# A decoder layer in periods: cross scores moved to the front, router rows turned in mid-period

## The chip, the core and the metric

The kernel runs on one core of a Trainium2 chip. Its engines work side by side and meet through semaphores: PE (TensorE) multiplies matrices and transposes by multiplying with an identity, VectorE (DVE) and ScalarE (ACT) work on 128 rows at a time, POOL (GpSimd) does small arithmetic and indirect DMAs, and SP (SyncE) issues the other DMAs. The metric is the device time of one run in microseconds (us), lower is better. Three runs of the kernel before took 2146.79, 2151.51 and 2153.34.

## The reference

One post-norm decoder layer for x of shape 4 x 512 x 256, in float32, with 16 heads of 64:

```python
# self attention: only the 51 largest of 512 scores in each row count
dots = jnp.einsum('bhid,bhjd->bhij', q, k) * scale
topk_vals, _ = jax.lax.top_k(dots, max(1, int(0.1 * n)))
dots = jnp.where(dots >= topk_vals[..., -1:], dots, mask_value)
out = einsum(softmax(dots), relu(v))          # then W_out and a bias
x = layernorm(x + out)
# cross attention to a context of 4 x 512 x 192, plain softmax, 16 heads
x = layernorm(x + softmax(q @ k.T / 8) @ v @ w_o + b_o)
# eight experts, the best two by a softmax router, their weights renormalised
expert_outputs = einsum(silu(gate) * up, down_proj)
x = layernorm(x + sum(expert_outputs * routed))
```

## The kernel before

**Groups and periods.** Two heads make a pair of 128 columns; 4 batches with 8 pairs make 32 pairs for each attention, and a pair is worked off in two groups of two query tiles each, so 64 self groups and 64 cross groups. The program is a loop over periods p. In period p every engine has its part of several groups: self scores of group p, the cuts that search for the 51st largest score for group p - 1, the second search for p - 2, masking, transposing and weighing for p - 3 and p - 4, and the whole of cross group c = p - 25. So periods 0 to 24 are self-only, 25 to 63 are fully fused (the last self work ends at 67), and 67 to 88 are cross-only. In odd periods the next self pair is projected (q, k, v), and in even ones from 26 on the next cross pair. In periods 36 to 39, 42 to 45, 52 to 55, 58 to 61 (and later) PE also makes one output tile (`L765`, sixteen matmul records), VectorE adds it to the residual and, after four, normalises the rows. Behind the periods come 39 pages of expert work.

**What sets the order.** No scheduler: each engine's row is the code as written in its loop body, and waits on semaphores tie the rows together. In PE's row a period runs: verdict sums of the search (`ok_ps`, `L698`); first half of the self scores (`self_scores(p, 0)`); transposes of the cross group before (`turn_cross`); weighing of the self values (`weigh_values`, `L599`, into `os_ps`); the spreading of the inverse sums (`spread_inverse`, `L609`); first half of the cross scores (`L585`, tile `sc`); and so on. Self and cross scores share the two banks `sc`; ScalarE copies self scores out (`s_sb`, `L863`) before cross scores may be written, and its exponentials (`px_sb`, `L894`) read cross scores before self scores may be written.

**Names.** Scores are made of a high and a low part of queries and keys: ScalarE rounds `qx_high`, `kx_high` (`L1009`, `L1007`) from the projection's bank, VectorE makes `qx_low`, `kx_low` (`L1145`, `L1150`) from what is left; `qs_*` and `ks_*` are the same for self attention. `neg_max` (`L1140`) is VectorE's row maximum of cross scores, which ScalarE's exponentials need. `rows_ok` (`L1111`, `L1112`) is VectorE's reading of the verdict sums, after which it branches to an exact search or goes on to mask (`ps_sb`, `L1131`); PE's weighing waits for it too, since the sums lie in its bank. The second search is `next_below` (`L1082` to `L1093`), then `pick`.

**V projection.** `project_v` makes a 512 x 128 value block in four chunks; each is the sum over two parts of the input, 128 and 128 rows for x, but 128 and 64 rows for the context (192 wide).

**Router.** The normalised rows of three batches are stored and loaded again, sorted, into `xk` (`load_sorted`, on SP). For batch b, `turn_rows` (PE, `L661`, into the banks `pt`) transposes them, `copy_x2` (ScalarE, `L913`) copies the result and `find_logits` (PE, `L669`) multiplies with the gate weights. FREE is period 73, SORT is 78. From period 79 VectorE works the routing off, one step a half period, until POOL can scatter the rows into pages (`L496`) from period 84 on. `x_pages` and part of `y_rows` are first filled with zeros (the blanks), four large DMAs that SP issues in period 74.

Of the kernel before, what the change touches and what calls it, by code (L numbers as in the profile page):

```python
# [15 lines left out]
P = 128  # L16
# [7 lines left out]
def decoder_kernel(nc, xT, x, ctxT, w_self, wo_self, bo_self, w_cross, wo_cross, bo_cross,  # L24
# [8 lines left out]
    NT = T // P  # L33
# [42 lines left out]
    with ExitStack() as ctx:  # L76
# [255 lines left out]
        def _(sp):  # L332
# [31 lines left out]
            for p in range(-1, LAST + GROUPS):  # L364
# [32 lines left out]
                if p == FREE + 1:  # L397

                    sp.wait_ge(page_consts, 6)
                    for third in range(3):  # L400
# [3 lines left out]
                    for b in range(B - 2):  # L404
                        load_sorted(b)
# [25 lines left out]
        def _(pool):  # L431
# [68 lines left out]
            for p in range(LAST + GROUPS):  # L500
# [28 lines left out]
                if p == SORT + 6:  # L529
# [35 lines left out]
        def _(pe):  # L565
# [5 lines left out]
            def project_v(w, in0, in1, rows):  # L571

                for c in range(NT):
                    tok = slice(c * P, (c + 1) * P)
                    nc.tensor.matmul(bank_a[:, tok], in0[:, tok], w[:, 2, 0, :], start=True, stop=False)  # L575
                    last = nc.tensor.matmul(bank_a[:, tok], in1[:, tok], w[0:rows, 2, 1, :], start=False, stop=True)  # L576
                return last
# [113 lines left out]
            for p in range(-1, LAST + GROUPS):  # L691
# [13 lines left out]
                if weigh is not None:  # L705
                    for h in range(2):
                        pe.wait_ge(turned_s[h], 2 * (weigh + 1))
                    pe.wait_ge(vs_copied, weigh // 2 + 1)
                    after(pe, ok_read, 2 * upto(p - 2, NG))
                    if weigh % 2 == 0:  # L710
                        after(pe, os_ready, weigh // 2)
                    weigh_values(os_ps, vs_sb[:, weigh // 2 % 3], ps_T, weigh % 2).then_inc(pvs_done, 1)
# [15 lines left out]
                cross_scores(p, 0)  # L728
# [39 lines left out]
                turn_cross(p, 2 * c)  # L768
                b = turning(p)
# [37 lines left out]
                b = p - SORT + 2  # L807
                if 0 <= b < B - 1:

                    pe.wait_ge(moe_loaded[b], 16)  # L810
                    for h in range(2):
                        pe.wait_ge(turned_s[h], 2 * NG)
                        after(pe, turned_x[h], upto(2 * c + 1, 2 * NG))
                    turn_rows(b, pt)
# [43 lines left out]
        def _(act):  # L858
# [61 lines left out]
            for p in range(-1, LAST + GROUPS):  # L920
# [34 lines left out]
                if p == SORT + 1:  # L955
# [622 lines left out]
```

## Time and profile before

| | before |
|---|---|
| three runs, us | 2146.79, 2151.51, 2153.34 |
| profiled execution, us | 2148.26 |
| its span, us | 2146.5 |
| PE busy | 1618.2 (75%) |
| PE weight loads busy | 1082.1 (50%) |
| VectorE busy | 1478.6 (69%) |
| ScalarE busy | 1510.5 (70%) |
| POOL busy | 325.1 (15%) |

The span runs from the first to the last instruction of the profiled execution; its own time has a little around it. Busy is time in which an engine executes; waiting for a semaphore, branching and issuing DMAs is not busy. Matmuls of this float32 kernel have two records each. The stages lie, by the timeline, at about 0 to 500 (self-only), 500 to 1560 (fused), 1560 to 1640 (the last self groups, with one exact search of 15 us), 1640 to 1962 (cross-only) and 1962 to 2147 (pages).

### The profile page before, as it was taken

How to read it: one execution, taken by the hardware profiler on the slowest of the kernel's cores; microseconds unless marked ns; L12 is line 12 of the kernel's file. 1: busy time of each engine (PE TensorE's matmuls, PEld its weight loads, DVE VectorE, ACT ScalarE, POOL GpSimd, SP SyncE). 2: the span in 40 equal slices, each digit the busy share in tenths (PEclk: the TensorE clock that was granted, in tenths of full speed). 3: DMA queues.
4: the chain of work that ended last, by engine and by line, in shares of the span. 5: the costliest groups of instructions: out<-in, count | busy, mean ns of one | idle time of the engine just before them, and what ended most of it. 6: DMA issues, size and time to landing. Idle time of an engine off the chain costs nothing.

```text
span 2146.5 us, 36160 instructions
## 1 busy us (share of the span) xinstructions
PE 1618.2 (75%) x9826; PEld 1082.1 (50%) x9826; DVE 1478.6 (69%) x3704; ACT 1510.5 (70%) x3759; POOL 325.1 (15%) x1060
## 2 busy tenths in 40 slices
PE   3655655767787788788788887887769888888992
PEld 2433433444555455555555555555445556546892
DVE  3878988888887877768788877787773323352525
ACT  5878887878888888778788888776844333353671
POOL 1112121111111111111111111111200000031106
PEclk8777877879989999989899999898878898899996
DMA  3000000000000000100100001000000024211334
GB/s 101 14 11 8 25 10 9 16 19 19 18 27 17 18 14 16 31 16 16 33 16 19 16 16 33 14 16 18 9 9 13 18 71 153 84 57 32 95 92 130
DMA packets 58276, 72.44 MB, mean 34 GB/s; under 512 B 6288, under 2 KB 51088, under 8 KB 57744
## 3 DMA queue, kind: packets, MB, share of 16 engines
q1 hardware_dynamic: 54928, 61.11, 9.2%
q0 software_dynamic: 3072, 8.39, 1.3%
q8 instruction: 83, 1.36, 0.3%
q14 instruction: 193, 1.58, 0.3%
HBM read 50.47 MB, written 19.01 MB: 32 GB/s over the span
## 4 chain that ended last, share of the span: by engine, by line
PE 38%; issue 27%; DVE 23%; ACT 6%; POOL 3%; DVEq 2%; DMA 1%; POOLq 0%; SPq 0%; ACTq 0%
PE sc L585 6%; PE os_ps L599 6%; PE pt L591 5%; PE bank_b L765 4%; DVE next L1093 4%; PE ox_ps L599 3%; DVE below L1082 3%; DVE neg_max L1140 3%; DVE ps_sb L1131 2%; PE sc L839 2%; PE bank_a L576 2%; PE bank_a L575 2%; POOL y_pick L548 1%; DVE below L1090 1%; PE bank_a L609 1%
## 5 line engine op out<-in xcount | busy, mean ns | idle before, releaser
L871 ACT ACTIVATE side_unused<-s_sb,neg_cut 128x512 bf16<-128x512 f32 x512 | 366.2, 736 | 0.2 <-POOL neg_cut L470 0.2
L894 ACT ACTIVATE px_sb<-sc,neg_max 128x512 f32<-128x512 f32 x256 | 174.4, 692 | 193.2 <-DVE neg_max L1140 193.2
L1140 DVE TENSOR_REDUCE neg_max<-sc 128x1 f32<-128x512 f32 x256 | 164.4, 683 | 208.2 <-PE sc L585 208.0
L1131 DVE SCALAR_TENSOR_TENSOR ps_sb<-s_sb,found,ps_sb 128x512 f32<-128x512 f32 x256 | 181.4, 745 | 120.9 <-issue 87.7
L863 ACT ACTIVATE s_sb<-sc 128x512 f32<-128x512 f32 x256 | 150.9, 601 | 138.6 <-PE sc L585 138.5
L591 PE MATMUL pt<-ident,ps_sb 128*128 128x128 f32 x1024 | 152.5, 293 | 97.8 <-ACT px_T L906 51.0
L599 PE MATMUL os_ps<-ps_T,vs_sb 128*64 128x256 f32 x1024 | 183.4, 520 | 35.4 <-DVE rows_ok L1112 35.4
L875 ACT ACTIVATE side<-s_sb,neg_cut 128x512 bf16<-128x512 f32 x256 | 183.8, 727 | 22.1 <-POOL neg_cut L454 22.0
L591 PEld LDWEIGHTS pt<-ident,ps_sb 128*128 128x128 f32 x1024 | 117.4, 148 | 157.3 <-issue 92.3
L906 ACT COPY px_T<-pt 128x512 f32<-128x512 f32 x256 | 139.6, 600 | 78.2 <-PE pt L591 76.7
L591 PE MATMUL pt<-ident,px_sb 128*128 128x128 f32 x1024 | 168.0, 313 | 25.9 <-ACT px_sb L894 24.6
L450 POOL TENSOR_SCALAR p_tmp<-sides 128x4 f32<-128x4 f32 x128 | 35.6, 278 | 930.8 <-ACT side_unused L871 930.8
L884 ACT ACTIVATE ps_sb<-s_sb,neg_top 128x512 f32<-128x512 f32 x256 | 172.2, 733 | 0.0
L591 PEld LDWEIGHTS pt<-ident,px_sb 128*128 128x128 f32 x1024 | 131.1, 159 | 80.6 <-ACT px_sb L894 40.6
L1090 DVE MATCH_REPLACE8 below<-next,below 128x512 f32<-128x512 f32 x256 | 170.9, 674 | 0.0
L1073 DVE MAX8 top<-s_sb 128x8 f32<-128x512 f32 x256 | 164.1, 681 | 9.2 <-ACT s_sb L863 6.4
L698 PE MATMUL os_ps<-row_ok,ones_col 128*1 128x4 f32 x128 | 12.3, 167 | 209.3 <-POOL row_ok L484 208.7
L1082 DVE SCALAR_TENSOR_TENSOR below<-side,s_sb 128x512 f32<-128x512 bf16 x256 | 164.9, 681 | 0.0
L1087 DVE MAX8 next<-below 128x8 f32<-128x512 f32 x256 | 164.0, 682 | 0.0
L1093 DVE MAX8 next<-below 128x8 f32<-128x512 f32 x256 | 163.3, 678 | 0.0
L599 PEld LDWEIGHTS os_ps<-ps_T,vs_sb 128*64 128x64 f32 x1024 | 96.2, 189 | 113.0 <-issue 102.3
L900 ACT COPY ps_T<-pt 128x512 f32<-128x512 f32 x256 | 137.2, 596 | 3.5 <-PE pt L591 3.5
(228 smaller groups left out, 3476.1 us busy)
## 6 DMA issues: line engine op xcount, KB each, us to landing
ws_pair<-w_self SPq DMA_DIRECT2D x96, 128.0 KB, 2.1
wx_pair<-w_cross SPq DMA_DIRECT2D x96, 128.0 KB, 2.0
x_pages<-blank SPq DMA_DIRECT2D x3, 1664.0 KB, 12.4
x_page<-x_pages SPq DMA_DIRECT2D x39, 128.0 KB, 2.1
y_rows<-y_page SPq DMA_DIRECT2D x39, 128.0 KB, 1.7
w_gu<-w_gate_up SPq DMA_DIRECT2D x8, 512.0 KB, 4.7
x_T<-xT SPq DMA_DIRECT2D x4, 512.0 KB, 4.0
x_res<-x SPq DMA_DIRECT2D x4, 512.0 KB, 3.9
```

The source lines that it names most:

```text
L591: last = nc.tensor.transpose(bank[:, c * P:(c + 1) * P], probs_tile[:, c * P:(c + 1) * P], ident[:])
L599: last = nc.tensor.matmul(bank[h * DH:(h + 1) * DH, half * 2 * P:(half + 1) * 2 * P], v[:, c, h * DH:(h + 1) * DH], tiles[:, h, c, :], sta ...
L871: ins = nc.scalar.activation(side_unused[:, i, :], s_sb[:, j, i, :], ACT.Sign, bias=neg_cut[:, j, c, i:i + 1], scale=1.0, accum_out=sides[ ...
L875: ins = nc.scalar.activation(side[:, j % 2, i, :], s_sb[:, j, i, :], ACT.Sign, bias=neg_cut[:, j, c, i:i + 1], scale=1.0, accum_out=sides[ ...
L884: nc.scalar.activation(ps_sb[:, i, :], s_sb[:, g % RING, i, :], ACT.Exp, bias=neg_top[:, g % RING, i:i + 1], scale=1.0).then_inc(exp_ready, 1)
L894: nc.scalar.activation(px_sb[:, k, :], sc[h][:], ACT.Exp, bias=neg_max[:, k:k + 1], scale=1.0, accum_out=sumx[:, pair % 2, at:at + 1]).the ...
L1073: nc.vector.max(top8[:, g % RING, i, :], s_sb[:, g % RING, i, :]).then_inc(top_ready, 1)
L1082: nc.vector.scalar_tensor_tensor(out=below[:, i % 2, :], in0=side[:, j % 2, i, :], scalar=-CUT, in1=s_sb[:, j, i, :], op0=ALU.mult, op1=AL ...
L1090: nc.vector.match_replace(below[:, i % 2, :], next16[:, i, 0:8], below[:, i % 2, :], TAKEN).then_inc(below_step, 1)
L1093: nc.vector.max(next16[:, i, 8:16], below[:, i % 2, :]).then_inc(below_step, 1)
L1131: nc.vector.scalar_tensor_tensor(out=ps_sb[:, i, :], in0=s_sb[:, g % RING, i, :], scalar=found[:, g % RING, 1, i:i + 1], in1=ps_sb[:, i, : ...
L1140: nc.vector.tensor_reduce(neg_max[:, k:k + 1], sc[h][:], AX.X, ALU.max, negate=True).then_inc(max_ready, 1)
```

## The change

PE: the first half of the cross scores moves ahead of the two spreads and of the weighing of self values. `project_v` goes through the four chunks with the first part of the input and then through the four with the second, in place of both parts chunk by chunk, and opens the bank once. ScalarE: `kx_high` moves ahead of the second pair of cross exponentials, and `qx_high` ahead of the last two counts. VectorE: the low part of the self queries moves behind the second search's second half. The router rows of batches 0 to 2 are turned one period later but in mid-period, with the logits at the end of the same period; all routing steps and the scatter follow one period later. SP loads the first two groups of sorted rows ahead of the blanks.

```diff
@@ SP, period 74
                     sp.wait_ge(page_consts, 6)
+                    for b in range(B - 2):
+                        load_sorted(b)
                     for third in range(3):
...
                     sp.dma_start(y_rows[EARLY_PAGES * PAGE:, :]...
-                    for b in range(B - 2):
-                        load_sorted(b)
@@ POOL
-                if p == SORT + 6:
+                if p == SORT + 7:
@@ PE, project_v
-                for c in range(NT):
-                    tok = slice(c * P, (c + 1) * P)
-                    nc.tensor.matmul(bank_a[:, tok], in0[:, tok], w[:, 2, 0, :], start=True, stop=False)
-                    last = nc.tensor.matmul(bank_a[:, tok], in1[:, tok], w[0:rows, 2, 1, :], start=False, stop=True)
+                for part, source in enumerate((in0, in1)):
+                    for c in range(NT):
+                        tok = slice(c * P, (c + 1) * P)
+                        last = nc.tensor.matmul(bank_a[:, tok], source[:, tok], w[0:(P, rows)[part], 2, part, :], start=(part == 0 and c == 0), stop=(part == 1 and c == NT - 1))
@@ PE, the period's row
-                if 0 <= p - SORT + 1 < B - 1:
-                    find_logits(p - SORT + 1)
                 turn_cross(p, 2 * c - 1)
-                if p == SORT + 3:
+                if p == SORT + 4:
                     count_places(0, 0, EARLY)
+                cross_scores(p, 0)
+                n = spread_self(p)
...
+                n = spread_cross(p)
...
                 if weigh is not None:
...
-                n = spread_self(p)
...
-                n = spread_cross(p)
...
-                cross_scores(p, 0)
                 turn_self(p, 0)
...
                 turn_cross(p, 2 * c)
+                b = p - SORT + 1
+                if 0 <= b < B - 1:
+
+                    pe.wait_ge(moe_loaded[b], 16)
+                    for h in range(2):
+                        pe.wait_ge(turned_s[h], 2 * NG)
+                        after(pe, turned_x[h], upto(2 * c + 1, 2 * NG))
+                    turn_rows(b, pt)
...
-                b = p - SORT + 2
+                b = p - SORT + 1
                 if 0 <= b < B - 1:
-
-                    pe.wait_ge(moe_loaded[b], 16)
...
-                    turn_rows(b, pt)
+                    find_logits(b)
@@ ScalarE
                 if crossing is not None:
                     copy_turned_cross(2 * crossing)
+                b = p - SORT + 1
+                if 0 <= b < B - 1:
+                    copy_x2(b, pt)
...
+                if k is not None:
+
+                    act.wait_ge(kx_proj, k + 1)
+                    after(act, sx_ready, TP * k)
+                    nc.scalar.mul(kx_high[:], bank_b[:], SCALE["cross"]).then_inc(kx_high_ready, 1)
                 if crossing is not None:
                     exp_cross(2 * crossing + 1, 0)
                     exp_cross(2 * crossing + 1, 1)
                 if old is not None:
                     copy_turned_self(old, 2)
                     copy_turned_self(old, 3)
+                if k is not None:
+
+                    act.wait_ge(qx_proj, k + 1)
+                    nc.scalar.copy(qx_high[:], bank_a[:]).then_inc(qx_high_ready, 1)
...
-                b = p - SORT + 2
-                if 0 <= b < B - 1:
-                    copy_x2(b, pt)
@@ VectorE
+                if low is not None:
+                    next_below(low, 2)
                 if m is not None:
                     rest_of_q(bank_a, qs_low, qs_high, qks_ready, qs_high_ready, m + 1)
                 if low is not None:
-                    next_below(low, 2)
                     pick(low)
```

Three places, as the built programs have them. PE at the start of an odd fused period, before (`qs`, `ks` are self scores, `qx`, `kx` cross scores, `px_sb` and `ps_sb` the cross and self probabilities):

```order
L698 MATMUL os_ps<-row_ok,ones_col 1x4
L585 MATMUL sc<-ks_high,qs_low 128x512 x2
L585 MATMUL sc<-ks_low,qs_high 128x512 x2
L585 MATMUL sc<-ks_high,qs_high 128x512 x2
L591 MATMUL pt<-ident,px_sb 128x128 x8
L599 MATMUL os_ps<-ps_T,vs_sb 64x256 x8
L609 MATMUL bank_b<-ident,invs 64x128 x8
L609 MATMUL bank_a<-ident,invx 64x128 x8
L585 MATMUL sc<-kx_high,qx_low 128x512 x2
L585 MATMUL sc<-kx_low,qx_high 128x512 x2
L585 MATMUL sc<-kx_high,qx_high 128x512 x2
L591 MATMUL pt<-ident,ps_sb 128x128 x8
```

and the same place now:

```order
L698 MATMUL os_ps<-row_ok,ones_col 1x4
L585 MATMUL sc<-ks_high,qs_low 128x512 x2
L585 MATMUL sc<-ks_low,qs_high 128x512 x2
L585 MATMUL sc<-ks_high,qs_high 128x512 x2
L591 MATMUL pt<-ident,px_sb 128x128 x8
L585 MATMUL sc<-kx_high,qx_low 128x512 x2
L585 MATMUL sc<-kx_low,qx_high 128x512 x2
L585 MATMUL sc<-kx_high,qx_high 128x512 x2
L609 MATMUL bank_b<-ident,invs 64x128 x8
L609 MATMUL bank_a<-ident,invx 64x128 x8
L599 MATMUL os_ps<-ps_T,vs_sb 64x256 x8
L591 MATMUL pt<-ident,ps_sb 128x128 x8
```

The six cross score matmuls went from behind the weighing and the spreads to directly behind the transposes, and the weighing went last. ScalarE at the end of an even fused period, before (`side` are the counts of the last cut):

```order
L906 COPY px_T<-pt 128x4x128 x2
L875 ACTIVATE side,sides<-s_sb,neg_cut 128x512 x2
L894 ACTIVATE px_sb,sumx<-sc,neg_max 128x512 x2
L900 COPY ps_T<-pt 128x4x128 x2
L875 ACTIVATE side,sides<-s_sb,neg_cut 128x512 x2
L1007 ACTIVATE kx_high<-bank_b 128x512
L1009 CAST qx_high<-bank_a 128x512
L884 ACTIVATE ps_sb<-s_sb,neg_top 128x512 x2
```

and now:

```order
L907 COPY px_T<-pt 128x4x128 x2
L876 ACTIVATE side,sides<-s_sb,neg_cut 128x512 x2
L1002 ACTIVATE kx_high<-bank_b 128x512
L895 ACTIVATE px_sb,sumx<-sc,neg_max 128x512 x2
L901 COPY ps_T<-pt 128x4x128 x2
L1012 CAST qx_high<-bank_a 128x512
L876 ACTIVATE side,sides<-s_sb,neg_cut 128x512 x2
L885 ACTIVATE ps_sb<-s_sb,neg_top 128x512 x2
```

The two high parts stand earlier by five and two instructions. PE around the first group of router rows, before, at the end of period 76 and the start of 77:

```order
L568 MATMUL bank_a<-x_T,wx_pair 128x512
L569 MATMUL bank_a<-x_T,wx_pair 128x512
L661 MATMUL pt<-ident,xk 128x128 x8
L669 MATMUL os_ps<-gw,x_T 128x8 x8
L591 MATMUL pt<-ident,px_sb 128x128 x8
L609 MATMUL bank_a<-ident,invx 64x128 x8
```

and now, in the second half of period 77:

```order
L763 MATMUL bank_b<-wo_x,ox_T 128x256 x8
L591 MATMUL pt<-ident,px_sb 128x128 x8
L661 MATMUL pt<-ident,xk 128x128 x8
L585 MATMUL sc<-kx_high,qx_low 128x512 x2
L585 MATMUL sc<-kx_low,qx_high 128x512 x2
L585 MATMUL sc<-kx_high,qx_high 128x512 x2
L669 MATMUL os_ps<-gw,x_T 128x8 x8
L591 MATMUL pt<-ident,px_sb 128x128 x8
```

Between the turning of the rows and their logits stands now a half of the cross scores, where nothing stood before.

## Rows read from the trace of the kernel before

**Rows 1.** Busy time by stretch, the fused and the cross-only stage (counts in brackets)
```profile
core 0: us, PE busy (x) PEld busy (x) DVE busy (x) ACT busy (x) POOL busy (x), PEclk, DMA share, GB/s
500.00:1560.00 1060.00, 852.40 (x5331) 556.53 (x5330) 834.10 (x2024) 862.22 (x2197) 155.52 (x595) 0.91 0.07 19
...
1640.00:1962.00 322.00, 274.87 (x1541) 178.52 (x1540) 109.73 (x261) 133.07 (x305) 31.44 (x33) 0.88 0.21 70
```

**Rows 2.** Waits of VectorE, 500 to 1560: us in total, times, longest
```profile
DVE neg_max L1140 <- PE sc L585: 58.6, 36, 6.9
DVE kx_low L1150 <- ACT kx_high L1007: 53.8, 20, 4.8
```

**Rows 3.** Waits of ScalarE, 500 to 1560
```profile
ACT px_sb L894 <- DVE neg_max L1140: 90.4, 39, 5.4
ACT s_sb L863 <- PE sc L585: 87.0, 36, 5.7
```

**Rows 4.** Timeline of VectorE, periods 50 and 51: start, us, [idle before]
```profile
1192.78 0.69 DVE L1150 SCALAR_TENSOR_TENSOR kx_low<-bank_b,kx_high 128x512 fp32r<-128x512 f32 x1 [2.58 <-ACT kx_high L1007]
...
1194.12 0.14 DVE L1112 TENSOR_REDUCE rows_ok<-os_ps 1x1 int32<-1x4 f32 x1
...
1199.03 1.29 DVE L1140 TENSOR_REDUCE neg_max<-sc 128x1 f32<-128x512 f32 x2 [0.77 <-PE sc L585]
```

**Rows 5.** Timeline of ScalarE, the same place
```profile
1188.44 0.69 ACT L894 ACTIVATE px_sb<-sc,neg_max 128x512 f32<-128x512 f32 x1 [0.90 <-DVE neg_max L1140]
...
1192.14 0.60 ACT L1007 ACTIVATE kx_high<-bank_b 128x512 fp32r<-128x512 f32 x1
...
1194.89 0.62 ACT L863 ACTIVATE s_sb<-sc 128x512 f32<-128x512 f32 x1
```

**Rows 6.** Timeline of PE, the same place
```profile
1190.92 1.09 PE L591 MATMUL pt<-ident,px_sb 128*128 128x128 f32 x8
1194.40 1.95 PE L599 MATMUL os_ps<-ps_T,vs_sb 128*64 128x256 f32 x16 [2.39 <-DVE rows_ok L1112]
1196.15 1.07 PE L609 MATMUL bank_b<-ident,invs 128*64 128x128 f32 x16
```

**Rows 7.** Timeline of ScalarE, period 53, behind an output tile
```profile
1259.79 0.60 ACT L863 ACTIVATE s_sb<-sc 128x512 f32<-128x512 f32 x1 [4.33 <-PE sc L585]
```

**Rows 8.** Timeline of PE, period 31
```profile
653.23 3.68 PE L599 MATMUL os_ps<-ps_T,vs_sb 128*64 128x256 f32 x16 [2.05 <-DVE rows_ok L1112]
```

**Rows 9.** Timeline of PE, a V projection of the context
```profile
1746.21 0.49 PE L575 MATMUL bank_a<-wx_pair,ctx_T 128*128 128x128 f32 x2
1746.63 0.48 PE L576 MATMUL bank_a<-wx_pair,ctx_T 64*128 64x128 f32 x2
```

**Rows 10.** Timeline of PE, a V projection of x
```profile
1210.67 0.39 PE L575 MATMUL bank_a<-ws_pair,x_T 128*128 128x128 f32 x2
1210.89 0.39 PE L576 MATMUL bank_a<-ws_pair,x_T 128*128 128x128 f32 x2
```

**Rows 11.** Waits of PE, 1640 to 1962
```profile
PE pt L591 <- ACT px_sb L894: 21.3, 11, 3.6
PE bank_a L609 <- DVE invx L1390: 10.9, 8, 2.4
PE os_ps L669 <- ACT x_T L913: 8.8, 3, 6.2
PE pt L661 <- DMA xk<-x_rows: 4.0, 1, 4.0
```

**Rows 12.** Timeline of PE, the router logits of period 78
```profile
1814.95 3.58 PE L669 MATMUL os_ps<-gw,x_T 128*128 128x8 f32 x16 [6.22 <-ACT x_T L913]
```

**Rows 13.** Busy time and granted clock about that place
```profile
1811.00:1832.00 21.00, 17.05 (x69) 12.28 (x70) 3.94 (x8) 5.61 (x13) 0.00 (x0) 0.52 0.21 70
```

**Rows 14.** Timeline of POOL, the last of 24 scattering issues
```profile
1938.22 0.96 POOL L496 DMA_INDIRECT x_pages<-xk,slot_i  x1 [0.31 <-issue]
```

**Rows 15.** Timeline of PE, the first page turned
```profile
1970.37 0.38 PE L685 MATMUL pt<-ident,x_page 128*128 128x128 f32 x2
```

**Rows 16.** Waits of VectorE, 60 to 500
```profile
DVE qs_low L1145 <- ACT qs_high L974: 3.9, 5, 1.5
```

More of the change, by code:

```diff
@@ L699, in _ @@
                 self_scores(p, 0)
-                if 0 <= p - SORT + 1 < B - 1:
-                    find_logits(p - SORT + 1)
                 turn_cross(p, 2 * c - 1)
-                if p == SORT + 3:
+                if p == SORT + 4:
                     count_places(0, 0, EARLY)
[L705 to L712, printed above, removed]
+                cross_scores(p, 0)
                 n = spread_self(p)
@@ L727, in _ @@
                     spread_inverse(bank_a, invx[:, n % 2]).then_inc(invx_spread, 1)
-                cross_scores(p, 0)
+                if weigh is not None:
+                    for h in range(2):
+                        pe.wait_ge(turned_s[h], 2 * (weigh + 1))
+                    pe.wait_ge(vs_copied, weigh // 2 + 1)
+                    after(pe, ok_read, 2 * upto(p - 2, NG))
+                    if weigh % 2 == 0:
+                        after(pe, os_ready, weigh // 2)
+                    weigh_values(os_ps, vs_sb[:, weigh // 2 % 3], ps_T, weigh % 2).then_inc(pvs_done, 1)
                 turn_self(p, 0)
@@ L768, in _ @@
                 turn_cross(p, 2 * c)
+                b = p - SORT + 1
+                if 0 <= b < B - 1:
+                    pe.wait_ge(moe_loaded[b], 16)
+                    for h in range(2):
+                        pe.wait_ge(turned_s[h], 2 * NG)
+                        after(pe, turned_x[h], upto(2 * c + 1, 2 * NG))
+                    turn_rows(b, pt)
                 b = turning(p)
@@ L806, in _ @@
                     project(bank_a, wx_pair, 0, x1_T[:, 0, :], x1_T[:, 1, :], P).then_inc(qx_proj, 1)
-                b = p - SORT + 2
+                b = p - SORT + 1
                 if 0 <= b < B - 1:
-                    pe.wait_ge(moe_loaded[b], 16)
-                    for h in range(2):
-                        pe.wait_ge(turned_s[h], 2 * NG)
-                        after(pe, turned_x[h], upto(2 * c + 1, 2 * NG))
-                    turn_rows(b, pt)
+                    find_logits(b)
                 if p in (DRAIN + 1, DRAIN + 2):
@@ L954, in _ @@
                     exp_cross(2 * crossing, 1)
-                if p == SORT + 1:
+                if p == SORT + 2:
                     route_exp(0, 0, EARLY)
@@ L1002, in _ @@
                     count(cut, 2, 3)
-                if k is not None:
-                    act.wait_ge(kx_proj, k + 1)
-                    after(act, sx_ready, TP * k)
-                    nc.scalar.mul(kx_high[:], bank_b[:], SCALE["cross"]).then_inc(kx_high_ready, 1)
-                    act.wait_ge(qx_proj, k + 1)
-                    nc.scalar.copy(qx_high[:], bank_a[:]).then_inc(qx_high_ready, 1)
                 if soon is not None:
@@ L1401, in _ @@
                     maxima(2 * crossing)
-                if p == SORT + 1:
+                if p == SORT + 2:
                     centre(0, 0, EARLY)
-                if p == SORT + 2:
+                if p == SORT + 3:
                     rank_ties(0, EARLY)
-                if p == SORT + 3:
+                if p == SORT + 4:
                     split_choices(0, EARLY)
-                if p == SORT + 4:
+                if p == SORT + 5:
                     count_rows(0, 0, EARLY)
-                if p == SORT + 5:
+                if p == SORT + 6:
                     find_offsets(0)
                     list_experts(0)
-                if p == SORT + 6:
+                if p == SORT + 7:
                     weigh_choices(0, EARLY)
@@ L1441, in _ @@
                     maxima(2 * crossing + 1)
-                if p == SORT + 1:
+                if p == SORT + 2:
                     find_best(0, 0, EARLY)
-                if p == SORT + 2:
+                if p == SORT + 3:
                     choose(0, 0, EARLY)
-                if p == SORT + 3:
+                if p == SORT + 4:
                     sum_tiles(0, 0, EARLY)
-                if p == SORT + 4:
+                if p == SORT + 5:
                     find_bases(0)
-                if p == SORT + 5:
+                if p == SORT + 6:
                     place_rows(0, 0, EARLY)
```

## The prediction, made before the changed kernel ran

> **What bounds the kernel now.** I read the busy time by stage first, then who waited for whom in each stage, then single periods on each engine, and last the matmuls of one projection. The reader is to see two different stages. In the fused stage (500 to 1560 us, periods 25 to about 64) no engine is full: PE, VectorE and ScalarE are busy 80, 79 and 81% of 1060 us [rows 1], so it is a loop of waits between them. VectorE waits 58.6 us for cross scores and 53.8 us, 2.58 at a time, for the high part of the cross keys [rows 2]; ScalarE waits 90.4 us for maxima and 87.0 us for self scores [rows 3]. In the cross-only stage (1640 to 1962) PE is busy 85% and the others under 42% [rows 1]: there each microsecond taken off PE's row is one off the span, and idle PE is charged in full.
>
> **The change part by part.** The sum goes against the profiled execution, 2148.3 us (span 2146.5 and 1.8 around it); the median of the three runs is 2151.5, so this execution is 0.1% below it.
>
> Cross keys and queries first on ScalarE. Today VectorE is done with its row at 1190.2 and starts kx_low at 1192.78 [rows 4], since kx_high stands last: between the exponentials (1188.44) and kx_high (1192.14) [rows 5] lie three pairs (exponentials, turned copies, counts), 3.70 us or 1.23 a pair. In the new order kx_high (0.60) stands ahead of the exponentials, where ScalarE waits 0.90 anyway [rows 5]; qx_high follows two pairs, at about 1188.4 + 2.5 = 1190.9 instead of 1192.6. So qx_low starts near 1191.5, 1.9 earlier, and what follows on VectorE with it (rows_ok at 1194.12 [rows 4], the check, masks, tops). The two counts that come later are read a period later: no cost.
>
> Cross scores ahead of spreads and value weighing. PE now sits idle 2.39 for rows_ok, then weighs (1.95), spreads two inverses (1.07 each), and only then makes the scores [rows 6]; VectorE's maxima wait 0.77 for them [rows 4]. Put in front, the scores wait for another thing: ScalarE's second copy of the period's self scores, which ends at 1194.89 + 0.62 = 1195.5 [rows 5], or 1194.9 with kx_high out of its way. The 0.77 goes; late next is PE itself, whose weighing, spreads and turning now all follow that copy, while before they followed rows_ok at 1194.26. So PE comes out about 0.65 later at everything behind, in odd periods; in even ones the shorter V projection (below) pays for it.
>
> What it is worth depends on the pair of periods. There are 19 pairs. In 11 no output tile is made: VectorE could be 1.9 + 0.77 earlier, ScalarE, which is nearly as full, about 2.1; bounds 0 and 2.7, taken 2.1 with the clock up. In 8 pairs an output tile stands between weighing and self scores, and ScalarE already waits 4.33 there for PE [rows 7]; the 0.65 is then paid on the path, and the maxima give about 0.8 back: bounds 0.8 either way, taken 0.
>
> Against it stands PE's clock. In one such period PE idled 2.05, and the weighing behind it took 3.68 [rows 8] instead of 1.95 [rows 6]: the lower of the two levels, 1.2 instead of 2.4 GHz, costs 1.7. Ten of the nineteen odd periods and most even ones pay this already. With the scores in front PE is idle from the end of its transposes (1190.92 + 1.09 = 1192.0 [rows 6]) to 1194.9, 2.9 instead of 2.39, and in even periods, by the same copies, about 2 where it had none (an estimate). If the other half of the odd periods pay 1.6 too, the 11 pairs give 2.1 - 0.8 = 1.3 on the mean, 14 us, and the 8 pairs nothing: fused stage -14. Bounds: -36 (2.7 x 11 + 0.8 x 8) and +8 (nothing in the 11, 0.8 lost in the 8, and 2 for starts that newly fall).
>
> The Trainium skill, "TensorE: Matmul & The Clock Gate", section "HAM oscillation — how this bites in real kernels", states that a PE left idle between bursts of matmuls falls back to half rate and begins the next burst slow, each time; by it alone all 38 starts of fused periods would pay 1.7, 65 us in place of some 42 that 25 of them pay now, and that eats the 23 of the 11 pairs: 2148 - 46 = 2102. The trace shows both outcomes, a full-rate start after 2.39 [rows 6] and a slow one after 2.05 [rows 8], so it bears the rule out for some waits and not for all. It is rival (a) below, and driven to its end rival (c).
>
> V projection in two passes. For the cross context the eight matmuls alternate between 128 and 64 partitions of weights, and start 0.42 apart (1746.21, 1746.63) [rows 9]; the same eight with 128 partitions throughout start 0.22 apart (1210.67, 1210.89) [rows 10]. So a change of height costs 0.20. Alternating, it is paid eight times: 8 x 0.42 = 3.3. With four tall then four short it is paid twice: 8 x 0.22 + 2 x 0.20 = 2.2. That is 1.2 a projection. Ten lie in the cross-only stage, all on PE's path: 12, and up to 22 where the slow ones among them (four run at the lower level) leave it sooner for being denser; taken 17. The nineteen in the fused stage are in the sum above; the self projection has no such change of height and gains nothing.
>
> Scores ahead of the spread in cross-only periods. PE waits 10.9 us, eight times, for the inverse [rows 11]; now the scores stand there and wait for qx_low alone, which is 0.6 earlier. I take 0.65 off each of six to eight: -4 (bounds 0, -5).
>
> Router rows. PE waits 8.8 and 4.0 us in three places for the copied rows and for their DMA [rows 11], 6.22 in one [rows 12]: there ScalarE's copy hangs behind an exponential that VectorE delays with a normalisation. Turned in mid-period, with logits at its end, the copy is covered by PE's next scores. Of the 12.8 waited, three waits of about 0.9 for the pt bank stay (an estimate; the transposes write the banks that ScalarE still copies from), and about 1 for the exponential that the normalisation still delays. On the other side the logits fill a wait for exponentials (21.3 in 11 [rows 11], taken 1.6) in two of three, and one set of logits takes 1.8 instead of 3.58 [rows 12] at full clock: 12.8 - 2.7 - 1.0 + 3.2 + 1.8 = 14 (bounds 10 and 16). PE runs at a clock of 0.52 for 21 us about these waits [rows 13], ten of which full speed would give back; what is not counted yet is the turning, scores and weighing in it, about 5, and with 3 for other slow stretches I take 8, bounds 4 and 13.
>
> Loading the sorted rows before the blanks takes SP's queue past four large blank writes; the rows are wanted later than before, so nothing waits, and the third group's load is still issued behind the queries' projection but wanted eight microseconds of PE work later. The routing steps come one period later. Their end is the scatter: 24 issues to 1938.22 + 0.96 [rows 14], and the first page is turned at 1970.37 [rows 15]; one period later (10 to 15) it still fits. Cross-only stage -43 (17 + 4 + 14 + 8), bounds -29 and -56.
>
> Low query part behind the second search. In the self-only stage VectorE waits 3.9 us for qs_high [rows 16]; the second search now covers it. PE's V projection waits for it instead, but PE next waits for the verdict of the pick anyway, which comes later. That is -3 (bounds 0, -4).
>
> Sum: 2148.3 - 14 - 43 - 3 = 2088; with all lower bounds 2148 + 8 - 29 - 0 = 2127, with all upper ones 2148.3 - 36 - 56 - 4 = 2052.
>
> **The rivals.**
> (a) The fused stage gives nothing: what VectorE no longer waits, ScalarE and PE do. For it: ScalarE's 87.0 us for self scores [rows 3], which lie behind PE's longer serial run. Against: the 2.58 is plainly ScalarE's order. 2148 - 43 - 3 = 2102.
> (b) The clock stays up throughout and all waits go: for it, [rows 6] shows a full-rate start after 2.39; against, [rows 8]. 2148 - 36 - 56 - 4 = 2052.
> (c) Slower: the wait for the self copies puts every start of a fused period at 1.2 GHz. There scores (1.0), two spreads (2.1) and weighing (1.95) would take 5 us more in an odd period, scores and weighing 3 in an even one, less about 2.2 paid now: 5.8 a pair, 110 in 19 pairs, of which ScalarE and VectorE hide perhaps half. It decides once the fused stage pays more than the 46 won elsewhere, 1.2 a period. About 2148 + 60 - 46 = 2162. Against: in [rows 8] the fall costs one weighing, 1.7, and not the whole run.
> (d) The reorder does not do what it says: the self copies come as late as rows_ok did, the moved rows wait where they stand, and only the 12 of the V projection is left, 2136, or nothing.
>
> **How the numbers follow.** Forecast 0.45, (a) 0.27, (b) 0.15, (c) 0.07, (d) 0.06. A measurement of this kernel can tell 0.3%, 6 us, from no change. Faster: the first three, and two thirds of (d): 0.91. Within 0.3%: 0.02. Slower: 0.07. The range, 2052 to 2130, takes in the bounds and leaves out (c) and part of (d).
>
> **What would show it.** In the profile after: kx_low's wait gone from VectorE's waits and qx_low waiting under 0.7; the maxima's waits in the fused stage under 20 us; PE's longest waits there for self copies, 2 to 3 at a time. V projections of 2.2 at full clock. No wait for the router rows or their copies over 1.5, the cross-only stage (1640 to 1962 now) near 280. Wrong would be: ScalarE's wait for self scores above 87.0 with the fused stage no shorter, or a mean PE clock in it below today's 0.91 [rows 1]; or pages that wait for the scatter.

## The result, and the profile after

The changed kernel takes 2096.2 us in the median of four runs (2093.0 to 2099.4), the kernel before 2151.9 on the same chip: a ratio of 0.9745, interval 0.9720 to 0.9771. The forecast was 2088, 8 us away, and its sign and size of gain held. Its parts did not: the experiments below show that several of its terms were off by 20 to 75 us each and that these misses cancel.

The stages, from the starts of ScalarE's first copy of self scores in periods 0, 25 and 63 and of its first cross exponentials in the groups of periods 64 and 65, and from the end of the last cross exponential (us, each from its profiled execution):

| stage | before | after | change |
|---|---|---|---|
| up to the first copy | 23.6 | 25.3 | +1.7 |
| self-only, periods 0 to 25 | 479.3 | 488.4 | +9.1 |
| fused, periods 25 to 63 | 1028.0 | 1024.3 | -3.7 |
| 63 to 65 | 66.4 | 59.1 | -7.3 |
| cross-only, from 65 | 365.2 | 316.7 | -48.5 |
| pages | 184.0 | 183.9 | -0.1 |

A stage figure, here and in the experiments, is that of one profiled execution, and the one of the kernel before took 2148.3, 10 to 12 less than its medians in the experiments, so that gains by stage come out some 10 us smaller in all than gains by ratio (the profiled executions of the runs "A, V and R" and "Each part where it gained" took 7 and 10 more than their medians).

Busy time by stretch, with the same columns as [rows 1]; the stretches are the fused and the cross-only stage, first of the kernel before:

```profile
503.00:1531.00 1028.00, 830.64 (x5182) 542.68 (x5180) 811.37 (x1967) 835.36 (x2130) 151.20 (x580) 0.92 0.07 20
1597.00:1962.00 365.00, 308.53 (x1774) 200.39 (x1773) 134.07 (x320) 155.34 (x353) 32.25 (x37) 0.88 0.19 63
```

and then of the changed one:

```profile
514.00:1538.00 1024.00, 818.13 (x5180) 539.83 (x5180) 804.38 (x1968) 835.06 (x2130) 134.17 (x580) 0.91 0.07 20
1597.00:1914.00 317.00, 274.52 (x1778) 184.44 (x1777) 133.78 (x320) 156.03 (x355) 32.28 (x37) 0.94 0.22 73
```

In the cross-only stage PE's clock went from 0.88 to 0.94 and its busy time fell by 34. In the fused stage the time is nearly as it was, although PE is busy 12.5 less and the waits have changed hands. VectorE's, 514 to 1538 (us in total, times, longest):

```profile
DVE ps_sb L1134 <- ACT ps_sb L885: 72.0, 43, 3.6
DVE y_sb L1168 <- PE bank_b L763: 59.0, 16, 4.6
DVE neg_max L1143 <- PE sc L585: 29.9, 21, 9.0
DVE qx_low L1148 <- ACT qx_high L1012: 23.9, 19, 2.3
...
DVE kx_low L1153 <- ACT kx_high L1002: 2.3, 4, 0.9
```

The wait for the high keys is gone, 53.8 to 2.3, and that for cross scores halved, 58.6 to 29.9 [rows 2] (49.1 and 54.0 on the fused stage alone, 503 to 1531). In their place stands the output tile, 59.0 instead of 15.3, and in part ScalarE's exponentials, 72.0 and 12.5 more without a name, where 25.6 and 40.4 stood before. ScalarE waits less for maxima, 19.9 against 90.4, and more for self scores, 119.3 against 87.0 [rows 3], and PE waits for ScalarE's copies of self scores; "issue" is a wait whose end the profile does not name:

```profile
ACT s_sb L864 <- PE sc L585: 119.3, 38, 5.7
ACT px_sb L895 <- DVE neg_max L1143: 19.9, 7, 3.9
ACT invs_wide L944 <- PE bank_b L609: 18.2, 16, 1.3
```

```profile
PE sc L585 <- issue: 51.5, 18, 3.2
...
PE sc L585 <- ACT s_sb L864: 46.2, 20, 3.5
```

So the loop of waits was not loosened: what VectorE won was given to PE to wait. Which part won and which lost can't be read from this profile alone, as all of them lie in one loop.

### The profile page after: what moved, and what is told of

It is laid out like the page before. It is cut to its first block, busy times and chain, and to the rows that moved or that the text cites. A ratio compares the mean times of both kernels' runs of the same rounds, so it can differ in the third digit from the quotient of the medians.

```text
span 2097.6 us, 36161 instructions
## 1 busy us (share of the span) xinstructions
PE 1571.9 (75%) x9826; PEld 1076.2 (51%) x9826; DVE 1470.7 (70%) x3704; ACT 1509.9 (72%) x3759; POOL 303.6 (14%) x1060
## 4 chain that ended last, share of the span: by engine, by line
PE 42%; issue 23%; ACT 15%; DVE 13%; POOL 4%; DVEq 1%; DMA 1%; ACTq 0%; POOLq 0%; SPq 0%
PE sc L585 8%; PE pt L591 5%; ACT side_unused L872 5%; PE bank_b L763 5%; PE ox_ps L599 5%; PE os_ps L599 4%; PE bank_a L576 4%; ACT s_sb L864 2%; PE sc L840 2%; ACT side L876 2%; DVE ps_sb L1134 2%; PE bank_b L609 2%; DVE next L1096 2%; DVE below L1085 2%; PE bank_a L609 2%
## 5 line engine op out<-in xcount | busy, mean ns | idle before, releaser
L585 PE MATMUL sc<-kx_high,qx_low 64*128 64x512 f32 x256 | 98.8, 604 | 110.7 <-issue 54.5
L450 POOL TENSOR_SCALAR p_tmp<-sides 128x4 f32<-128x4 f32 x128 | 28.5, 222 | 1031.7 <-ACT side_unused L872 1031.7
L591 PE MATMUL pt<-ident,px_sb 128*128 128x128 f32 x1024 | 151.8, 292 | 23.1 <-ACT px_sb L895 22.9
L591 PEld LDWEIGHTS pt<-ident,px_sb 128*128 128x128 f32 x1024 | 118.0, 148 | 75.2 <-ACT px_sb L895 39.6
L599 PE MATMUL os_ps<-ps_T,vs_sb 128*64 128x256 f32 x1024 | 151.6, 448 | 0.0
L599 PE MATMUL ox_ps<-px_T,vx_sb 128*64 128x256 f32 x1024 | 125.8, 388 | 0.0
```

The costliest lines, as they stand in the source:

```text
L585: ins = nc.tensor.matmul(sc[h][:], queries[rows, cols], keys[rows, :], start=(m == 0), stop=(m == 2))
L591: last = nc.tensor.transpose(bank[:, c * P:(c + 1) * P], probs_tile[:, c * P:(c + 1) * P], ident[:])
L599: last = nc.tensor.matmul(bank[h * DH:(h + 1) * DH, half * 2 * P:(half + 1) * 2 * P], v[:, c, h * DH:(h + 1) * DH], tiles[:, h, c, :], sta ...
```

## The experiments

The change has five parts that can be made apart. I call them A (high keys and queries first on ScalarE), P (PE's scores and spreads ahead of the weighing), V (V projection in two passes), R (router rows, loads and routing) and Q (low query part behind the second search). Ratios are to the kernel before on the same chip, whose median was 2158 to 2161 there.

### All but Q

```
-if low is not None:
-    next_below(low, 2)
 if m is not None:
     rest_of_q(...)
 if low is not None:
+    next_below(low, 2)
     pick(low)
```
(the order of before: rest_of_q first)

> The changed kernel with the low query part back in front of the second search, all else as changed. Theory: the self-only stage lost 10 us by this step (it begins its 25th period at 513.6 instead of 502.8), because PE's V projection waits for the low part, starts late and at the low clock (3.5 instead of 2.0 us) and the verdict of the pick stands behind it on PE. Then the time falls by 7 to 14, to about 2083 to 2089, VectorE's wait for the verdict (15.9 us in that stage) goes back to about 4, and the 25th period begins near 504. Rival: 1.7 us of it is the slower first loads and the rest comes from the two-pass V projection, which the self-only stage has too; then the time falls by 3 at most, to 2093 or more, and the 25th period still begins after 510.

Measured: 2125.1, ratio 0.9840 (0.9820 to 0.9859). The theory held for the self-only stage, which went back to 478.2, with 3.5 of waits for the verdict (15.9 in the changed kernel); but the run is 20 us slower than the changed kernel by the ratios, not faster. So both theories fell: the fused stage grew from 1024.3 to 1061.7. I had not asked what Q does there. The row that answers is VectorE's, 503 to 1564 of this run:

```profile
DVE qs_low L1148 <- ACT qs_high L975: 45.3, 19, 4.0
```

### V alone

```
-for c in range(NT):  (128 partitions of weights, then 64, for each c)
+for part, source in enumerate((in0, in1)):
+    for c in range(NT):
```

> The kernel before with the two-pass V projection alone. Theory of the prediction: ten context projections in the cross-only stage lose 1.2 each and the slow ones more, all on PE's path: 12 to 22 off that stage, 0 to 5 off the fused stage, 2130 to 2139 in all. Rival one: PE's shorter run is given back as a wait (for exponentials, for the inverse), and only half reaches the end: 2143 or more. Rival two: the two passes fill a bank that the self-only stage also uses and cost there: that stage would be longer than 479 by over 2.

Measured: 2117.1, ratio 0.9793 (0.9761 to 0.9825). The cross-only stage gave 29.0 (336.2), the fused stage 7.7, the self-only stage nothing: the theory's mechanism with more than its size, and both rivals fell. The self projections are made in two passes and with one opening of the bank too, so it is not the single opening that pays. The last ten context projections, from the first matmul to what follows them, went from 43.4 to 25.6 us together. That is 17.8, and the stage's busy time shows where most of the excess came from, PE's clock, 0.92 instead of 0.88, and with it PE busy 28.3 less:

```profile
1592.00:1928.00 336.00, 280.26 (x1774) 188.06 (x1773) 133.98 (x320) 155.31 (x353) 32.25 (x37) 0.92 0.21 68
```

### A alone

```
 count(cut, 2, 0); count(cut, 2, 1)
+kx_high
 exp_cross(2 * crossing + 1, 0 and 1); copy_turned_self(old, 2 and 3)
+qx_high
 count(cut, 2, 2); count(cut, 2, 3)
-kx_high; qx_high
```

> The kernel before with the high parts of cross keys and queries moved forward on ScalarE, nothing else. Theory: VectorE's wait of 2.58 for the high keys falls under 0.7, and with the verdict read 1.9 earlier the 11 pairs of periods without an output tile gain 1 to 2 each; the periods that turn rows of x (40 and 56) lose 1 to 3 each, since the high queries now hold up two counts while PE is late with the query projection: 2151 - 16 + 4 = 2139 (2132 to 2146). Rival: without the scores in front VectorE meets the maxima earlier and waits for them instead (0.77 + 1.9): 2148 to 2152.

Measured: 2104.5, ratio 0.9734 (0.9711 to 0.9757), faster than either theory allowed. The fused stage fell by 35.3, the cross-only stage by 6.6. By pairs of periods: from 26 on, the eight and a half without output tile or turning lost 22.6 together, 2.7 each, more than the theory had; the eight with an output tile lost 9.7, where I had expected nothing; the two that turn rows lost 1.8 and did not grow.

### All but P

```
+weigh_values(...)
+spread_inverse(bank_b, ...); spread_inverse(bank_a, ...)
 cross_scores(p, 0)
-spread_inverse(bank_b, ...); spread_inverse(bank_a, ...)
-weigh_values(...)
```

> The changed kernel with PE's order of before in the first half of a period (value weighing, spread inverses, then cross scores), all else as changed. Theory of the prediction: the scores in front remove a wait of 0.77 for maxima and four microseconds in the cross-only stage; without them the time rises by 4 to 12, to 2100 to 2108. Rival: the scores in front make PE wait 2.5 for the second copy of self scores, start 19 odd periods at the low clock and push the output tile later (VectorE's waits for output tiles rose from 15 to 59 us, ScalarE's for self scores from 87 to 119); then weighing first is faster by 5 to 20 in the fused stage, less 4 in the cross-only stage: 2080 to 2095.

Measured: 2031.6, ratio 0.9402 (0.9382 to 0.9422): 3.5% less than the changed kernel by the ratios. The prediction's theory fell, and the rival was right in its sign and too small by about 50. The fused stage is 949.8, so P costs 74.5 of it here.

### A, V and R

> The kernel before with three parts: the two-pass V projection, the high parts forward on ScalarE, the router rows in mid-period; neither PE's new order nor the low query part moved. Theory: the low query part behind the second search is worth 30 to 37 in the fused stage (there its wait for ScalarE's high part stood at the head of VectorE's search, 1.5 to 4 at a time behind an output tile) and costs 5 to 10 in the self-only stage; so this run is 25 to 30 longer than the run with four parts (2031.6): 2055 to 2065, with a fused stage (periods 25 to 63) of 980 to 990 instead of 950. Rival: the 43 that the four parts gained in that stage over the ScalarE move alone come from the V projection freeing PE once ScalarE is ahead; then this run is within 8 of the other, 2024 to 2040, with a fused stage below 960.

Measured: 2052.2, ratio 0.9509 (0.9469 to 0.9550), some 21 above the run with Q as well, and 3 below the theory's range. The theory held in the main: the fused stage is 979.2, so without P, too, Q gives 29.4 there (up to 7 less, as the profiled execution was above its median), while it takes 3.9 in the self-only stage. Rows of this run show how, in period 37 (start, us, [idle before]). VectorE first:

```profile
812.93 0.69 DVE L1148 TENSOR_TENSOR qs_low<-bank_a,qs_high 128x512 fp32r<-128x512 f32 x1 [1.50 <-ACT qs_high L975]
813.54 0.68 DVE L1085 SCALAR_TENSOR_TENSOR below<-side,s_sb 128x512 f32<-128x512 bf16 x1
```

The second search, whose data had long been there, starts 1.5 + 0.6 late, because qs_low stands ahead of it and waits for ScalarE, which waits for PE's output tile. The verdict of the search then comes late, and PE idles and goes on at the lower clock (0.50 from 822 to 825):

```profile
820.95 0.19 PE L698 MATMUL os_ps<-row_ok,ones_col 128*1 128x4 f32 x2 [1.71 <-POOL row_ok L484]
822.04 0.79 PE L585 MATMUL sc<-ks_high,qs_low 64*128 64x512 f32 x2 [0.90 <-DVE ks_low L1153]
...
823.62 1.97 PE L591 MATMUL pt<-ident,px_sb 128*128 128x128 f32 x8
```

In the run with Q (all but P) PE has no idle time ahead of the same verdict and keeps its rate:

```profile
818.16 0.19 PE L698 MATMUL os_ps<-row_ok,ones_col 128*1 128x4 f32 x2
819.25 0.50 PE L585 MATMUL sc<-ks_high,qs_low 64*128 64x512 f32 x2 [0.89 <-DVE ks_low L1153]
...
820.15 1.09 PE L591 MATMUL pt<-ident,px_sb 128*128 128x128 f32 x8
```

### R alone

> The kernel before with the router rows part alone (turned in mid-period, logits at the period's end, loads before the blanks, routing one period later). Theory of the prediction: 14 of waits and 8 of clock off the cross-only stage, none elsewhere: 2159 - 22 = 2137 against this chip's 2159. Rival: V projection (29 off that stage in its run), the ScalarE move (7) and the scores in front (8) leave only 5 of the 48 for it, since they raise the same clock; alone it gives more than 5, up to 25, but what it shares with the others shows as a sum of parts above 48.

Measured: 2132.5, ratio 0.9892 (0.9842 to 0.9941). The cross-only stage gave 17.1 (348.1), the others nothing; by the medians it is 25 in all, so the theory's 22 lies between. The sharing that the rival named shows as well: the parts alone (V 29.0, A 6.6, R 17.1) sum to 52.7, but the run with these three gave 39.8 of the stage (325.4), so some 13 is shared. P alone lengthens the stage by 2.7; with the rest there it gives 8.1, which makes the 48.5 of all five.

### P alone

> The kernel before with PE's new order alone (cross scores, spreads, value weighing in the first half of a period). Theory of the prediction: PE is 0.65 late behind the second copy of the self scores, the wait of 0.77 for maxima goes, the clock takes 0.8 in 11 pairs, the cross-only stage gains 4: within 10 of the kernel before, 2150 to 2170. Rival, from the run without this part (128 faster than before, the changed kernel only 55): PE's weighing, spreads and output tile stand 3 later in every period than behind the verdict, and most of the starts are at the low clock; then the fused stage grows by 40 to 75, 2190 to 2235.

Measured: 2210.4, ratio 1.0240 (1.0195 to 1.0285). The prediction's theory fell and the rival held: the fused stage grew by 67.0 against the profile of before (the medians differ by 53 in all). It grew in every kind of pair: the eight and a half plain ones by 15.2, the two that turn by 5.7, and the eight with an output tile by 45.4, 5.7 each. PE's busy time and clock in that stage of this run, and then in the run with all but P:

```profile
502.00:1597.00 1095.00, 858.44 (x5180) 557.60 (x5180) 805.80 (x1968) 838.74 (x2130) 135.94 (x580) 0.89 0.06 18
```

```profile
511.00:1461.00 950.00, 793.78 (x5185) 526.43 (x5182) 805.20 (x1968) 832.94 (x2130) 140.23 (x580) 0.94 0.07 21
```

The same matmuls kept PE busy for 858.4 here and 830.6 in the kernel before, at a clock of 0.89 and 0.92: 28 of the 67 is the lower clock, the other 39 PE standing still.

### Each part where it gained

```
-cross_scores(p, 0); spread_inverse(bank_b, ...); spread_inverse(bank_a, ...)
+if p >= NG: cross_scores(p, 0)
 weigh_values(...)
+spread_inverse(bank_b, ...); spread_inverse(bank_a, ...)
+if p < NG: cross_scores(p, 0)
...
-if m is not None: rest_of_q(...)    (behind the second search)
+if m is not None and p < SHIFT: rest_of_q(...)     (ahead of it)
+if m is not None and p >= SHIFT: rest_of_q(...)    (behind it)
```

> All parts, each only where it gained: V projection, ScalarE move and router rows as changed; the low query part behind the second search from period 25 on; PE's new order from period 64 on only (scores in front where no self scores are copied any more). Theory: the run without PE's new order (2031.6) less 6 to 8 for the self-only stage, less 8 to 10 for the cross-only stage and period 64: 2012 to 2020. Rival: what the cross-only stage gained by the order was given by the state of the clock that the longer fused stage left behind; then 2022 to 2028.

Measured: 2009.0, ratio 0.9313 (0.9273 to 0.9352), 3 below the theory's range; the rival fell. The stages that were to gain did, by less than expected: self-only 480.9 (485.5 without the restriction of Q), cross-only 319.1 (324.8). The rest of the 22.6 cannot be placed, since the profiled execution took 2019.4.

### The same with a wait ahead of the weighing

```
+if SHIFT <= p < NG:
+    pe.wait_ge(ss_copied, GT * p + 2)
```

> The fastest version so far, with one wait more and no instruction moved: in the fused periods PE's value weighing waits for the second copy of the period's self scores, the wait that the scores in front brought with them. Theory: the price of PE's new order (67 in the fused stage) is this wait and what the clock takes for it, not the order of the three blocks; the copy ends some 2.8 behind the verdict for which the weighing waits now. Then the fused stage (periods 25 to 63) goes from 950 to 1000 or more, the whole to 2060 to 2080. Rival: the order itself costs (weighing and spreads behind the scores hold up the output tile and ScalarE's widened inverses); then a wait alone adds 10 to 25, 2019 to 2035.

Measured: 2129.1, ratio 0.9864 (0.9827 to 0.9902), 120 more, of which 108 lie in the fused stage; the theory's size was too low, by 49 at its upper end. No instruction is moved, so the rival, that the order itself costs, fell, and the wait alone costs more than P did: here the scores come last, and VectorE's wait for them went from 32.0 to 146.1. PE's wait, and VectorE's, 506 to 1564:

```profile
PE os_ps L599 <- ACT s_sb L869: 82.9, 38, 3.4
```

```profile
DVE neg_max L1148 <- PE sc L585: 146.1, 39, 6.4
```

### Scores between weighing and spreads

```
 weigh_values(...)
+if p < NG: cross_scores(p, 0)
 spread_inverse(bank_b, ...); spread_inverse(bank_a, ...)
-if p < NG: cross_scores(p, 0)
```

> The fastest version so far, with the cross scores of the fused periods behind the weighing but ahead of the spreads. Theory: the weighing fills most of the wait for the self copies (it ends 0.7 before the copy does), so only some 0.7 to 1.0 of an odd period is lost in the eight pairs with an output tile and nothing in the others: 0 to 12 longer than 2009, 2009 to 2021. Rival: the spreads behind the scores are what costs (ScalarE waited 30 for widened inverses in the changed kernel, under 1 without the new order): 2035 to 2060.

Measured: 2006.6, ratio 0.9301 (0.9266 to 0.9335), the lowest of all; its interval overlaps that of the version above, so that it is the better one is not shown. The rival fell: spreads behind the scores do no harm. So what costs in P is the wait for the copies ahead of the weighing, not the scores' place ahead of the spreads. The theory's loss in the output-tile pairs is not seen (418.4 against 417.8 for the eight, the latter from the long execution), and the time is 2 below its range. VectorE's wait for cross scores is 15.1 and the clock 0.96, 505 to 1446:

```profile
DVE neg_max L1146 <- PE sc L585: 15.1, 14, 5.2
```

```profile
505.00:1446.00 941.00, 784.43 (x5180) 513.75 (x5178) 806.14 (x1968) 834.83 (x2131) 136.21 (x580) 0.96 0.07 21
```

## Why the prediction came out near, and which steps failed

What the parts gave, us, against what they were priced at:

| part | forecast | fused, measured | other stages, measured |
|---|---|---|---|
| A | -14 with P | -35 alone | cross-only -7 |
| P | in the -14; cross-only -4 | +67 alone, +74 with the rest there | cross-only +3 alone, -8 with the rest there |
| Q | -3, self-only | -29 without P, -37 with it | self-only +4 without P, +10 with it |
| V | -17 | -8 | cross-only -29 |
| R | -14, and -8 for the clock | 0 | cross-only -17 |

These are differences of profiles. By the medians A alone gave 55, V 43 and R 25, and P took 53, where the spans of the profiled executions have 41, 33, 16 and 63.

**Scores in front: the step on PE's start failed, in two ways.** The prediction compared the end of the self copies with rows_ok where it stood before, and found PE 0.65 late, in odd periods; the even ones it took as paid for by the V projection, and the clock it charged to half of the odd starts. The first failure is the comparison. A moves rows_ok forward by itself, so with A there P has to be compared with the kernel with A and without P. There the weighing starts on the verdict, before the copies; with P all three blocks start behind the second copy. PE in period 37 of the run with all but P, whose first self copy starts at 796.83:

```profile
795.38 1.95 PE L599 MATMUL os_ps<-ps_T,vs_sb 128*64 128x256 f32 x16 [0.38 <-DVE rows_ok L1115]
797.13 1.07 PE L609 MATMUL bank_b<-ident,invs 128*64 128x128 f32 x16
...
799.01 0.49 PE L585 MATMUL sc<-kx_high,qx_low 64*128 64x512 f32 x2
...
805.42 0.91 PE L763 MATMUL bank_b<-wo_s,os_T 128*128 128x256 f32 x3
```

and of the changed kernel, whose first self copy starts at 808.55 and whose second is done at 809.73:

```profile
809.93 0.79 PE L585 MATMUL sc<-kx_high,qx_low 64*128 64x512 f32 x2 [3.20 <-issue]
...
811.51 1.92 PE L609 MATMUL bank_b<-ident,invs 128*64 128x128 f32 x16
...
814.14 1.89 PE L599 MATMUL os_ps<-ps_T,vs_sb 128*64 128x256 f32 x16
...
820.58 0.70 PE L763 MATMUL bank_b<-wo_s,os_T 128*128 128x256 f32 x2
```

The output tile starts 8.6 behind the first copy in the one and 12.0 in the other: 3.4 late, not 0.65. The three blocks start 2.8 later against that copy (1.4 behind it instead of 1.4 ahead), the clock takes 1.5 (0.79 for 0.49, 1.92 for 1.07), and some 0.9 comes back from a short wait further on. In the same rows the scores themselves, which were to come earlier, come only 0.8 earlier by the same measure (1.4 behind the copy instead of 2.2). The eight output-tile pairs, priced at 0 with bounds of 0.8, pay 5.7 each.

The second failure is the even periods and the clock, for P alone cost as much (67), in a kernel whose rows_ok stands where the prediction read it. There PE's three blocks start 1.3 later in odd periods, which is what [rows 4] and [rows 5] give while kx_high is still in the way (1195.5 less 1194.26), but also 1.6 later in even ones, in which PE did not idle there before; and they take 1.0 longer in both (means of periods 26 to 61, against the first self copy). Periods 36 and 37 of the kernel before, first copies at 782.61 and 809.22:

```profile
782.54 2.39 PE L599 MATMUL os_ps<-ps_T,vs_sb 128*64 128x256 f32 x16
...
809.31 1.95 PE L599 MATMUL os_ps<-ps_T,vs_sb 128*64 128x256 f32 x16 [2.40 <-DVE rows_ok L1112]
```

and of P alone, first copies at 790.11 and 819.47:

```profile
791.43 0.79 PE L585 MATMUL sc<-kx_high,qx_low 64*128 64x512 f32 x2 [2.10 <-ACT s_sb L863]
...
820.86 0.80 PE L585 MATMUL sc<-kx_high,qx_low 64*128 64x512 f32 x2 [3.68 <-issue]
```

Of the 67, 27.6 lie in even periods (those that turn rows left out). The prediction had named an idle of about 2 for them and put no price on it. Rival (c), at 0.07, came nearest to P's price (60), though by the clock alone, which is 28 of the 67; it did not decide because A and Q, which it did not reprice, gave 64 to 72 back. The prediction's own sign of being wrong appeared: ScalarE's wait for self scores went above 87.0, and the fused stage is only 3.7 shorter, its clock 0.91 where the same stretch had 0.92 before.

In the cross-only stage P's -4 came as -8, but not by its mechanism: with the rest there PE's wait of 9.6 for the inverse was replaced by one of 9.2 for qx_low, and the gain is PE's busy time, 281.9 to 274.5, at a clock of 0.94 instead of 0.92.

Behind the idle 3.20 above the granted clock was 0.50 (809.9 to 811.5), the lower of its two levels. An idle 2.67 went both ways: in period 28 of the changed kernel the scores behind it started slow, at a clock of 0.50, and in period 36 at the full rate:

```profile
585.29 0.80 PE L585 MATMUL sc<-kx_high,qx_low 64*128 64x512 f32 x2 [2.67 <-ACT s_sb L864]
...
783.95 0.50 PE L585 MATMUL sc<-kx_high,qx_low 64*128 64x512 f32 x2 [2.67 <-ACT s_sb L864]
```

The Trainium skill ("TensorE: Matmul & The Clock Gate", section "HAM oscillation — how this bites in real kernels") has a gap between bursts make the next burst start slow. The trace agrees for the 3.20 and the first 2.67 and not for the second, so the length of a gap does not by itself tell what it costs.

**A: the mechanism held, its size was too low.** kx_low's wait went, 2.7 a plain pair were won against 2.1 taken; what was missed is that pairs with an output tile gain too. qx_low was to wait under 0.7; it waits 1.26 on the mean (23.9 in 19), and 0.66 without P (12.6 in 19 in the run with all but P).

**Q: wrong stage, wrong sign.** Priced by its wait in the self-only stage [rows 16], on the ground that PE waits for the verdict anyway. PE does, but the V projection that now waits for qs_low stands ahead of the verdict's matmul, starts at the lower clock (0.54 from 236.7 to 240.1) and is done after the verdict's data. PE at the end of period 11 of the changed kernel; the data (row_ok on POOL) were ready at 238.84:

```profile
236.68 3.53 PE L576 MATMUL bank_a<-ws_pair,x_T 128*128 128x128 f32 x16 [3.66 <-DVE qs_low L1148]
240.14 0.19 PE L698 MATMUL os_ps<-row_ok,ones_col 128*1 128x4 f32 x2
```

That is 1.3 late, and VectorE's rows_ok waits 1.03 for it. The fused stage, where Q pays, was left out of the working altogether.

**V and the clock: right in kind, 29 instead of 17.** A context projection of the cross-only stage now takes 2.17 at the full rate, where 2.2 was forecast instead of 3.3, and the ten together gave 17.8: for the projections themselves the 17 was right. The Trainium skill, "TensorEngine Tiling (Array Packing)", section "Key Properties", says that a change of the array's tiling mode drains TensorE. The 0.20 a change of [rows 9] fits that; that it is a drain, no row shows. What was missed is the clock of the matmuls around them. The 8 for the clock was ascribed to R; the run with V alone raised it from 0.88 to 0.92, R alone to 0.90.

**R: near its term.** 17.1 against 14 and a share of the 8. Of PE's waits for the router rows, 12.8 before, the three for the pt bank that the prediction left remain, and 0.5 (1597 to 1914):

```profile
PE pt L661 <- ACT px_T L907: 2.9, 3, 1.2
...
PE os_ps L669 <- ACT x_T L914: 0.5, 2, 0.3
```

The pages did not wait for the scatter: the last issue is at 1905.12, the first page is turned at 1921.58.

So the total came out near by luck, by cancellation: in the fused stage A, V and Q gave 72 to 80 where A and P together were priced at 14, and P took 67 to 74. The total shows nothing of that. One sum in the prediction is off by itself: the lower bounds of the cross-only terms (12, 0, 10 and 4) make 26, not 29, so the sum with all lower bounds is 2130, not 2127.

## What to carry to other kernels

An instruction that is moved forward in an engine's row takes its wait along: everything behind it now waits for that as well, so compare its release with that of the instruction it overtakes, in every kind of period and in the kernel with all the other parts of the change, not in the kernel before. Look for every stage in which a moved instruction stands, not the one whose wait put you on to it. And when a change of several parts nets little in a stage, take it apart: here one of five parts ate what two others gave. Leaving it out turned 2.6% into 6.0%, and keeping it and Q only where each gained made it 6.9%.

## What the runs showed of the hardware

What I had not expected is how much of a wait of PE comes back as clock: in P alone 28 of 67 us were the same matmuls, slower. The converse, too: the version with scores between weighing and spreads, with PE idle for less of it (157 us instead of 197), runs the fused stage at a granted clock of 0.96, against 0.92 before (503 to 1531), and its matmuls take 46 us less of PE's time there (784.4 instead of 830.6). V has its share in this: with V alone PE is busy 809.0 there, at 0.92, so some 25 of the 46 go with the clock.
